# Issuing score products for the row maxima twice into the same bank

## The edit

The products of a unit are issued `times` times into the same bank, each with `start=True`, so that the second writes the same numbers over the first; VectorE is released only after the last. The first group doubles units 2 to 6 of each head (20 of 28 units), and the 14 units in front of the loop double units 2 to 13 (12 of 14). The units within the loop are as they were.

```diff
     def tensor(pe):
-        def unit(n, u):
+        def unit(n, u, times=1):
...
             if before is not None:
                 pe.wait_ge(red, before + 1)
-            for col, i, k0, kn in pieces:
+            for col, i, k0, kn in pieces * times:
                 mm = nc.tensor.matmul(m.ps[:, bank, col:col + kn], Q[0:MASKED, HG * n + h, P * i:P * i + P],
                                       keys(m, MASKED, HG * n + h, k0, kn), start=True, stop=True)
             mm.then_inc(nat, 1)
...
             for u in range(NU // HG * h, NU // HG * (h + 1)):
-                unit(0, u)
+                unit(0, u, 2 if u % (NU // HG) >= 2 else 1)
...
         for u in range(FRONT):
-            unit(1, u)
+            unit(1, u, 2 if u >= 2 else 1)
             if u >= FRONT - len(first_scores):
                 scores(0, *first_scores[u - FRONT + len(first_scores)])
```

## What the kernel has to compute

```python
q = x @ Wq
k, v = jnp.split(jnp.concatenate((mem, x), axis=1) @ Wkv, 2, axis=-1)
dots = jnp.einsum('bhid,bhjd->bhij', q, k) * scale        # 16 heads of 16 channels
dots = jnp.where(j_idx > i_idx + mem_len, -jnp.inf, dots)
attn = jax.nn.softmax(dots, axis=-1)
out = jnp.einsum('bhij,bhjd->bhid', attn, v)
```

## Baseline

| | before |
|---|---|
| time, median of 3 (lowest, highest) | 294.2 us (293.61, 294.96) |
| time of the profiled execution | 294.03 us |
| span of its slowest core (core 6) | 292.3 us |
| spans of the eight cores | 289.1 to 292.3 us |
| mean granted TensorE clock, by core | 0.917 to 0.940 |
| TensorE matmuls busy | 246.0 us (84%) |
| VectorE busy | 184.8 us (63%) |
| ScalarE busy | 138.3 us (47%) |
| maximum products (L1244) | 128 + 32 matmuls for all groups |

### Profiler output for the unedited kernel

How to read it: one execution, slowest core, us unless ns; L and a number is a source line. 1 busy time by engine, 2 the same in 40 slices (tenths; PEclk the granted TensorE clock), 3 DMA queues, 4 the chain that set the end, 5 groups by cost and what they waited for, 6 DMA issues and landing times.

```text
span 292.3 us, 5573 instructions; the slowest of 8 cores (289.1 to 292.3 us)
## 1 busy us (share of the span) xinstructions
PE 246.0 (84%) x2196; PEld 153.8 (53%) x2196; DVE 184.8 (63%) x433; ACT 138.3 (47%) x239; POOL 73.1 (25%) x110
## 2 busy tenths in 40 slices
PE   6663768848888888899989989897999997999980
PEld 6533436635554522333433423265878885888870
DVE  1749969943378676876987999974448952020135
ACT  5201254395542436559988578655672111110121
POOL 8900091023000061112112123100561441043220
PEclk9975596987999869999999999999999999999997
DMA  6222008007342147638327339800000000000002
GB/s 168 88 89 63 4 9 41 0 19 175 123 84 87 61 145 128 137 106 240 122 81 229 125 87 305 258 3 3 2 4 0 2 0 6 0 2 0 0 0 72
DMA packets 13606, 22.44 MB, mean 77 GB/s; under 512 B 3463, under 2 KB 9767, under 8 KB 13575
## 3 DMA queue, kind: packets, MB, share of 16 engines
q10 hardware_dynamic: 4672, 11.78, 13.6%
q1 hardware_dynamic: 7815, 10.01, 13.0%
q0 software_dynamic: 1088, 0.22, 1.7%
HBM read 18.94 MB, written 3.13 MB: 75 GB/s over the span
## 4 chain that ended last, share of the span: by engine, by line
PE 63%; DVE 14%; ACT 10%; issue 8%; DMA 2%; ACTq 1%; DVEq 0%
PE psum L1669 20%; PE psum L1302 7%; PE psum L1244 6%; PE psum L1285 6%; PE psum L1724 5%; ACT probabilities L1115 3%; PE psum L807 3%; PE psum L851 3%; PE psum L575 2%; DMA d_fa_reward_by_group<-in_conv_rows 2%; PE psum L1760 2%; DVE x L1165 2%; PE psum L819 2%; DVE ln_stats L479 2%; PE psum L586 1%
## 5 line engine op out<-in xcount | busy, mean ns | idle before, releaser
L1115 ACT ACTIVATE probabilities<-psum 128x1024 f32<-128x1024 f32 (+3 forms) x72 | 51.0, 742 | 24.2 <-PE psum L1285 23.7
L1165 DVE CUSTOM_DVE_ANT_0 x<-psum,causal_mask 128x410 bf16<-128x410 f32 x64 | 39.8, 634 | 15.7 <-PE psum L1244 15.7
L1244 PE MATMUL psum<-k_rows_early,q_rows 100*128 100x154 bf16 (+2 forms) x128 | 31.3, 305 | 3.3 <-DVE max_partial L1165 1.3
L1168 DVE TENSOR_REDUCE max_partial<-psum 128x1 f32<-128x512 f32 (+1 forms) x48 | 29.7, 619 | 6.5 <-PE psum L1244 6.0
L1054 POOL TENSOR_SCALAR_AFFINE_SELECT probabilities<-probabilities 128x256 f32<-128x256 f32 x32 | 14.0, 439 | 67.3 <-ACT probabilities L1115 67.2
L123 POOL TENSOR_TENSOR gated_low<-gated_raw,gated_high 128x512 fp32r<-128x512 f32 x14 | 18.1, 1291 | 45.6 <-DVE gated_high L1626 25.0
L1302 PE MATMUL psum<-probabilities,v_rows 128*32 128x512 f32 (+3 forms) x288 | 28.1, 461 | 0.2
L1669 PE MATMUL psum<-gelu_low,h_T_rounded 128*128 128x512 f32 x64 | 25.0, 391 | 1.5 <-ACT gelu_raw L1517 1.5
L1669 PE MATMUL psum<-gated_low,h_T_rounded 128*128 128x512 f32 x64 | 25.2, 393 | 0.1
L1669 PE MATMUL psum<-gelu_high,h_T_rounded 128*128 128x512 f32 x64 | 25.0, 390 | 0.0
L1669 PE MATMUL psum<-gated_high,h_T_rounded 128*128 128x512 f32 x64 | 24.9, 390 | 0.0
(11 more groups left out here) (236 smaller groups left out, 505.5 us busy)
## 6 DMA issues: line engine op xcount, KB each, us to landing
h_T_raw<-in_h_T ACTq DMA_DIRECT2D x16, 512.0 KB, 5.0
w_T_raw<-in_w_T ACTq DMA_DIRECT2D x6, 512.0 KB, 5.6
k_scratch<-parts SPq DMA_DIRECT2D x4, 384.0 KB, 3.2
x<-in_x SPq DMA_DIRECT2D x1, 1024.0 KB, 7.8
q_scratch<-parts SPq DMA_DIRECT2D x2, 384.0 KB, 7.0
k_rows_early<-k_scratch SPq DMA_DIRECT2D x3, 252.0 KB
q_rows<-q_scratch SPq DMA_DIRECT2D x3, 192.0 KB
k_rows_late<-k_scratch SPq DMA_DIRECT2D x3, 192.0 KB
```

Of the source, the lines that this page charges most:

```text
L1115: act.activation(PR[:, gs % RPS, pr, :, off:512], m.ps[:, b0:b0 + 2, off:512], ACT.Exp).then_inc(e_dn, 1)
L1165: v.tensor_tensor_reduce(masked[k % 2][:, 0:width], bank, m.mask[:, mask:mask + width], 1.0, LOWEST, ALU.add, ALU.max, mxp[:, h, tiles, c] ...
L1168: v.tensor_reduce(mxp[:, h, tiles, c], bank.rearrange("p (a b) -> p a b", a=number), AX_X, ALU.max).then_inc(red, 1)
L1244: mm = nc.tensor.matmul(m.ps[:, bank, col:col + kn], Q[0:MASKED, HG * n + h, P * i:P * i + P], keys(m, MASKED, HG * n + h, k0, kn), start= ...
```

## Measured

Slower: a run takes 1.6% more time than it did.

The changed kernel is slower: 301.0 us median of 4 runs against 294.6 us for the kernel before beside it, and a ratio of 1.0161 with a 95% interval of 1.0106 to 1.0216. The medians contain disturbed runs (up to 319.5 us); the ratio leaves them out. By the ratio the loss is 294.6 x 0.0161 = 4.7 us (3.1 to 6.4). The profiled execution took 299.85 us, and its slowest core, core 4, spans 298.1 us where core 6 had 292.3.

What follows compares the result with a forecast made beforehand. It took TensorE to limit the attention stage and the layers behind it. Gains of 3.8 us against costs of 2.7 us left 1.1 us off; it kept near this sum and predicted 293.0 us, range 290.8 to 295.4.

Steps and rivals of the forecast that it cites:

- what the repeats cost and give: In and around the attention heads: repeats cost 2.7 us together and give back 3.8 us together, so 1.1 us off.
- a shift there should reach the end: TensorE limits the attention stage and the layers behind it, so time shifted in attention should reach the kernel's end.
- The strongest way to the other side: Clock falls behind unrepeated stretches: cost about 3.5 us, part of the gain, near 296.5 us; slower by over 0.5%: 0.23.
- hold the upper level: In attention: with TensorE at its upper level, the twelve value products take 1.47 us and not 2.34.
- The repeats of heads 0 and 1: Five later units cost 0.96 us more per head, with no wait to hide them: 1.9 us for both heads.
- The net of cost and gain: Over the attention stage: 3.8 us of gain against 2.7 us of cost, 1.1 us off.
- the 1.6 us awaited: Behind the VectorE-paced stretch from 88.0 to 93.4 us: 3.5 us at clock 0.54 give back 1.6 us in all.
- fit under VectorE: Apart from heads 0 and 1, head 3's last unit and the last four front units, repeats fit under VectorE.
- 0.3 gained: The VectorE-paced stretch before the 4.0 us at clock 0.53 gives back some 0.3 us.
- 1.9 gained less 0.7 lost: The 4.0 us at clock 0.53 give back 1.9; the last four front units, interleaved with first scores, add 0.7.

## Afterwards

### Why the prediction was wrong

**The main cause.** The prediction was 293.0 us, 0.4% faster, and the kernel became 1.6% slower (ratio 1.0161, 1.0106 to 1.0216). The repeated products did not cause this. The 90 instructions that they add to TensorE's program moved the branch in front of the feed-forward network to a place where the block of instructions with its target has not arrived yet. TensorE then stands idle for 2.9 to 4.0 us on every core where it waited 0.69, and the products behind run at the lower clock, 16.5 to 17.5 us for the up products and not 15.1. Wait and up products (the first products of that network) together grew by 3.6 to 5.3 us by core, by 4.7 on core 4, the slowest, which is the size of the loss that the ratio shows (4.7 us). Two runs show it: with 45 short products (32x32) in the gaps of the projections and no score product doubled, so that the branch stands in the same place, the kernel before took 1.019 times its time (1.010 to 1.028); with the score products doubled and 83 short products added, which put the branch 256 instructions behind its place in the kernel before, it took 0.997 times (0.994 to 1.000).

**The step that failed.** The prediction summed what the repeats cost and give where they stand, and took for granted that "a shift there should reach the end", so that nothing further on would change. The sum had no term for the length of the program. The strongest way to the other side that it named, a clock that falls all the same with the repeats running at the lower level, did not happen: on the slowest core the granted clock was 1.00 from 88.0 to 96.9 us and from 104.4 to 111.0.

**Why this place.** TensorE's program has three branches, each of which jumps over one form of a layer to the other; the one that waits is the first. In the programs as built its target stands 265 instructions behind it (3,704 and 3,969 before, 3,794 and 4,059 after). Instructions come in packets of 16 KB (0.36 MB in 22 packets before), and the one in the idle time is a single such packet. The trace's record of the branch itself lasts 0.36 to 0.37 us by core before and 2.62 to 3.55 after. The Trainium skill, page "Runtime: NRT & Kernel Launch", section "Instruction fetch mechanics", says that the sequencer is refilled in blocks of 16 KiB, 256 instructions, and that a taken branch whose target lies outside the current two pages forces a fetch before execution can go on. The second and third branch agree with it: their targets are 521 and 772 instructions on, and their records last 3.2 to 3.7 us in the kernel before already. The first branch does not: its target lies in the next block in both kernels, as the count below shows, and yet TensorE waits in the changed one; there the measurement decides.

Where the blocks begin can be read in the convolution, whose 512 short products (two instructions each) run faster than they are fetched. Core 6 before, then core 4 after (start, duration, instructions, and in brackets the idle time ahead of them):

```profile
20.83 1.41 PE L575 MATMUL psum<-x_by_chunk,toeplitz 32*32 32x32 f32 x139 [2.44 <-DVE part_sums_times_c L243]
25.08 1.93 PE L575 MATMUL psum<-x_by_chunk,toeplitz 32*32 32x32 f32 x128 [2.83 <-issue]
28.82 1.93 PE L575 MATMUL psum<-x_by_chunk,toeplitz 32*32 32x32 f32 x128 [1.81 <-issue]
```

```profile
21.61 2.13 PE L575 MATMUL psum<-x_by_chunk,toeplitz 32*32 32x32 f32 x139 [2.44 <-DVE part_sums_times_c L243]
26.21 1.93 PE L575 MATMUL psum<-x_by_chunk,toeplitz 32*32 32x32 f32 x128 [2.48 <-issue]
29.94 1.93 PE L575 MATMUL psum<-x_by_chunk,toeplitz 32*32 32x32 f32 x128 [1.80 <-issue]
```

The 139th product ends with instruction 967 in both kernels, so blocks begin at 968 and every 256 instructions behind it, among them at 3,528, 3,784 and 4,040. Before, the branch stands 176 instructions behind the start of its block, and the packet that brought the next block had started 10.6 to 12.0 us ahead of it. In the changed kernel it stands 10 behind, and the next block is not there yet. So TensorE does not pay for a jump over a whole block, but for a branch that follows too soon on the start of its own. On core 5 of the changed kernel the packet even starts ahead of the branch, whose record starts at 199.05 us (stretch; length; busy time of PE, PEld, DVE, ACT, POOL; granted clock, DMA share, GB/s):

```profile
198.00:198.90 0.90, 0.66 (x4) 0.42 (x4) 0.33 (x2) 0.64 (x3) 0.00 (x0) 1.00 0.00 0
198.90:199.90 1.00, 0.00 (x0) 0.00 (x0) 0.83 (x2) 0.98 (x2) 0.00 (x0) 1.00 0.08 16
```

TensorE goes on 2.4 to 2.9 us behind the start of the packet there, on every core, and 2.3 to 3.3 us behind it in the convolution. The numbers of instructions that were added ahead of the branch fit: 0, 154 (90 + 64) and 256 put the branch 176, 74 and 176 instructions behind the start of its block and are good; 90 puts it 10 behind and is bad, with empty instructions, with short products and with repeated ones. How wide the bad range is between 10 and 74 was not measured.

**The clock kept.** That doubling the products would hold the upper level was right: 0.54 (93.4 to 96.9 us), 0.50 and 0.53 (104.4 to 111.0) on core 6 before became 1.00 on core 4 after. Cores 1 and 5, which had been at 0.50 from 105 to 112 us, took 124.9 and 123.4 us from the first unit to the last transpose before, and 121.7 and 121.8 after.

**The cost on the path.** The repeats of heads 0 and 1 were put at 0.96 us each, as no wait hides them. That was right: from the first unit to the last value products it took 17.69 us where it was 15.69, and with those two heads left single the stretch from the first unit to the first score product was 1.9 us shorter.

**The gain, too large.** The net of cost and gain was forecast as 1.1 us faster for core 6. From the first unit to the last transpose core 6 took 121.8 us before and 121.8 after. Of the 1.6 us awaited from the 3.5 us at a clock of 0.54, 1.3 came: from the start of the last value products to the sixteen small products behind the projections it took 6.2 us (93.44 to 99.60) before and 4.9 (95.48 to 100.35) on core 4 after. In front of the attention loop the repeats did not fit under VectorE as assumed: from there to the first score product it took 7.2 us (99.60 to 106.8) before and 7.5 (100.35 to 107.9) after on the same two cores, 0.3 lost where 0.3 gained had been forecast. Behind the first score product, up to the last transpose, core 6 gained 1.2 us (92.6 to 91.4), as forecast (1.9 gained less 0.7 lost). The two terms that missed, by 0.3 and 0.6, make up 0.9 of the missing 1.1 us; the rest is within what these starts are read to.

**Core by core.** The change makes the cores alike rather than faster: from the first unit to the last transpose 119.8 to 124.9 us became 121.7 to 121.8, apart from cores 4 and 7 with 123.2 and 123.3. Those two waited for DMAs: the chain of core 4 has 9.98 us for the later keys and 6.65 for the rows of maxima, that of core 7 10.42 and 6.69. On core 4, the slowest, this is 1.4 us of the 5.8 by which the slowest span grew, beside the 4.7 of wait and up products. The changed kernel with 83 short products has 121.7 to 121.8 on all eight, so the doubling does not always bring this wait with it.

### What to carry to other kernels

A program with branches has a cost that depends on where the branch stands: here it was bad 10 instructions behind the start of a block of 256 and good 74 and 176 behind. It also depends on what is queued in front: the second branch of the kernel before takes 3.3 to 3.6 us, but with some 3 us of products still to run TensorE is idle for 0.1 to 0.4 us only. When instructions are added or taken away anywhere ahead of it, look at the first instruction behind every branch for new idle time put down to "issue", and test it with as many harmless instructions in the old kernel. Before judging a change of a few microseconds, compare it with the old kernel at equal program length, or the place of a branch is taken for the effect of the change. A filler that keeps TensorE's clock up costs time where no wait stands beside it, so it belongs only where another engine sets the pace, here heads 2 and 3 and not 0 and 1.

### What the runs showed of the hardware

- One fetch of 16 KB in the way of a branch costs TensorE some 3 us of idle time (0.69 to 3.69 us on core 0), and the clock that falls with it 1.4 to 2.3 us more in the up products: 0.51 for the next 3.5 us on core 4.
- The fetch of the block with the target does not wait for the branch: in the profiles of the three kernels with the wait (the changed one and the one before with 90 empty instructions or 45 short products) the packet started ahead of the branch on five cores, by 0.09 to 0.28 us, and these had the five shortest branch records, 2.12 to 2.74 us against 3.15 to 3.99.
- Short products can run faster than they are fetched: 128 of them (256 instructions) take 1.93 us in the convolution of the kernel before, and 1.81 us of idle time follow.
- Empty semaphore increments follow each other on TensorE's queue every 0.15 us (90 in 13.6 us). That is far more than a short product: 15 of these with their loads took 0.53 us (48.68 to 49.21 on core 0), and 45 left the start of the first unit where it was, 73.8 to 77.0 us against 73.8 to 78.1.
- 90 further instructions make the wait whether they are score products, empty instructions or short products, so the kind does not matter.
